# A fused adapter-FFN kernel: the low parts of its tile loop are made on VectorE instead of GpSimd

## The chip, the cores and the metric

The kernel runs on one core of a Trainium2 chip. The metric is device time in microseconds (us), the median of several executions. Before the change it is 327.85 us (three runs, 327.64 to 329.2).

## What is computed

For x of shape 8 x 128 x 512 in fp32 the reference computes two residual layers. The first is a gated feed-forward block with per-sample adapters, followed by a dense layer with adapters:

```python
gate = lora_add(einsum('bnh,fh->bnf', x, W_gate), x, A_gate, B_gate)
up   = lora_add(einsum('bnh,fh->bnf', x, W_up), x, A_up, B_up)
act  = silu(gate) * up                                   # F = 1376
down = lora_add(einsum('bnf,hf->bnh', act, W_down), act, A_down, B_down)
x    = x + down @ kernel + bias + adapter terms          # L0_ffn
y    = einsum('bsi,boi->bso', x, weight[adapter_ids])    # a weight per sample
x    = x + y @ W_base.T + b_base + top-2 expert adapters of y
```

## The kernel before

Tokens are handled in two halves of 4 samples (512 tokens each), one after the other (`h` = 0, 1). Within a half, the feature dimension F is cut into 11 tiles of 128 (`FT = 11`), and a loop over these tiles computes gate, up and the product, and adds the tile's part of down into four PSUM banks.

To keep fp32 accuracy TensorE works on pairs of a rounded "high" part and a "low" part (the whole minus the high part). Each product of two such numbers takes three matmuls: high x high, high x low, low x high (`three`, L889). So every operand is prepared twice: ScalarE rounds it (`rnd`, L458), and another engine subtracts (`sub`). Before the change GpSimd (`sub` at L409) makes the low parts of all weights: gate/up tiles (`split_gu`, 128x1024), down tiles with their small adapter slice (`split_wd`, 128x512 and 128x64), the constants of the later stages (`split_const`, 11 pieces of 128x512 in the first half only), and the expert weights (the loop that counts `l1_lo`). VectorE (`sub` at L667) makes those of activations and of the up-adapters.

Each engine has its own instruction stream, written out by hand in program order, and engines meet only at semaphores. In trip t, VectorE's `step(t)` (L737) does, in this order: extra work of the first half (adapter preparation), `product` (waits for silu and for the up projection of tile t), `split_b` (adapter rows of tile t+1), `rest_act` (low part of the activation, after ScalarE's `round_act`), then more extra work: in the first half `eff_out`, `fold` and `split_bd` in certain trips. ScalarE's `step(t)` rounds the gate/up tile t+1 first, then does silu, the down tile, the activation, and in the first half the constant of trip t (for t below 7 right behind the activation; from 7 on after VectorE's `fold`).

TensorE's stream (L935 on): gate and up of tile t+1 (`hidden`), the down adapter of tile t (`down_adapter`, which waits for `act_lo` and `wd_lo` of tile t), in the first half some small adapter matmuls, then `down` of tile t. Two places in the first half matter here: `turn_aeff(0)` at the start of trip 6 waits for `eff_ok` (VectorE's `eff_out` of step 6), and `turn_aeff(1)` at the start of trip 7 waits for `fold_ok` (VectorE's `fold` of step 7). In the first trip of the first half, `down_adapter` of tile 0 comes right after gate and up of tile 1. At the start of the second half TensorE runs `x_adapter`, the gate projection of the half's tile 0, and then `adapt_tile0`, which waits for `t_ok` (the low parts of the projected adapter inputs, on VectorE behind `split_x`, the four final additions of the first half at L881, and `split_b`).

SyncE's queue issues the loads in program order, and each waits until the buffer's previous user is done: gate/up for `gu_lo`, down for `wd_lo`, adapter rows for `b_ok`, constants for `c_lo`. There are two buffers of each.

Of the kernel before, what the change touches and what calls it, by code (L numbers as in the profile page):

```python
# [18 lines left out]
FT = -(-F // P)  # L19
PAIRS = (FT - 1) // 2  # L20
LORAS, RANK = 16, 16
# [16 lines left out]
HI, LO = 0, 1  # L38
# [3 lines left out]
def adaln_ffn_kernel(nc, lora_idx, expert_idx, xT, w_gu, w_d, a_gu, b_gu, a_d, b_d, smalls,  # L42
                     consts, lora_ab, shared_ab, l1_w, beff_out, outT):
    ctx = ExitStack()
    with ctx:
# [26 lines left out]
        def gu_tile(s, hl):  # L72
            return gu[:, s * 2048 + hl * 1024:s * 2048 + (hl + 1) * 1024]

        def wd_tile(s, hl):
            return da[:, s * 1024 + hl * 512:s * 1024 + (hl + 1) * 512]
# [27 lines left out]
        raw_gu = sb("gu_raw", [P, 2, 1024])  # L104
        raw_wd = sb("wd_raw", [P, 2, 512])
        raw_ad = sb("ad_raw", [P, NB, FT * RANK])
        ad_hl = sb("ad_hl", [P, 2, NB, 2, RANK], F32R)
# [278 lines left out]
        @block.gpsimd  # L386
        def _(pool):
            def make_constants():

                pool.wait_ge(table_ok, 1)  # L390
                pool.wait_ge(zeros_ok, 2)
                pool.wait_ge(gu_lo, 2)
                for t in (tdT, t_own):
                    nc.gpsimd.memset(f32(t[quarter(3), :]), 0.0).then_inc(quarter_ok, 1)
                pool.wait_ge(quarter_ok, 2)
                nc.gpsimd.memset(ident[:, :], 0.0).then_inc(ident0, 1)
                pool.wait_ge(ident0, 1)
                nc.gpsimd.affine_select(out=ident[:, :], in_=ident[:, :], compare_op=ALU.not_equal, fill=1.0, base=0,
                                        pattern=[[-1, P]], channel_multiplier=1).then_inc(ident_ok, 1)
                for e in range(EXPERTS):  # L400
                    nc.gpsimd.memset(expert_no[:, :].rearrange("p (n e) -> p n e", e=EXPERTS)[:, :, e:e + 1],
                                     float(e)).then_inc(nums_ok, 1)

            nc.gpsimd.memset(table[:, 0:1], 0.0).then_inc(table_ok, 1)

            for t in (tT[0], tT[1]):
                nc.gpsimd.memset(f32(t[:, :]), 0.0).then_inc(zeros_ok, 1)

            def sub(out_, whole, hi):  # L409
                return nc.gpsimd.tensor_tensor(out_, whole, f32(hi), ALU.subtract)  # L410

            def split_gu(t, s):
                pool.wait_ge(gu_hi, t + 1)
                sub(gu_tile(s, LO), raw_gu[:, s, :], gu_tile(s, HI)).then_inc(gu_lo, 1)

            def split_wd(t, f, s):
                pool.wait_ge(wd_hi, t + 1)
                sub(ad_hl[:, s, :, LO, :], raw_ad[:, :, f * RANK:(f + 1) * RANK], ad_hl[:, s, :, HI, :])
                sub(wd_tile(s, LO), raw_wd[:, s, :], wd_tile(s, HI)).then_inc(wd_lo, 1)

            def split_const(f, s):
                pool.wait_ge(c_hi, f + 1)
                sub(c_hl[:, LO, f * 512:(f + 1) * 512], raw_c[:, s, :], c_hl[:, HI, f * 512:(f + 1) * 512]).then_inc(c_lo, 1)

            def split_a(h):
                for g in range(2):
                    pool.wait_ge(a_hi, 2 * h + g + 1)
                    sub(a_part(g, LO), twice(raw_a[:, :, g * RANK:(g + 1) * RANK]), a_part(g, HI)).then_inc(a_lo, 1)


            for c in range(HC):
                last = c == HC - 1
                cols = slice(c * 2 * P, (c + 1) * 2 * P)
                pool.wait_ge(gu_hi if last else w0_hi, 1 if last else c + 1)
                sub(gu_tile(0, LO)[:, cols], raw_gu[:, 0, cols], gu_tile(0, HI)[:, cols]).then_inc(gu_lo if last else w0_lo, 1)
            for h in range(HALVES):
                split_gu(FT * h + 1, 1)
                if h == 0:
                    make_constants()
                for t in range(FT):  # L440
                    if 0 < t < FT - 1:
                        split_gu(FT * h + t + 1, (t + 1) % 2)
                    split_wd(FT * h + t, t, t % 2)
                    if h == 0:
                        split_const(t, t % 2)

                for b in range(NB):
                    for c in range(HC):
                        pool.wait_ge(l1_hi, (NB * h + b) * HC + c + 1)
                        cols = slice(c * 512, (c + 1) * 512)  # L450
                        sub(l1_tile(b, LO)[:, cols], ring[:, b % 2, cols], l1_tile(b, HI)[:, cols]).then_inc(l1_lo, 1)
                if h + 1 < HALVES:
                    split_a(h + 1)
                    split_gu(FT * (h + 1), 0)

        @block.scalar
        def _(act_e):
# [208 lines left out]
        def _(dve):  # L666
# [9 lines left out]
            def split_x(h):  # L676
                for c in range(HC):
                    dve.wait_ge(x_hi, HC * h + c + 1)
                    sub(xw[:, LO, c, :], ring[:, 0, c * 512:(c + 1) * 512], xw[:, HI, c, :]).then_inc(x_lo, 1)

            def split_b(t, s):
                dve.wait_ge(b_hi, t + 1)
                lo_in_rows(b_fin[:, s].rearrange("p k g n -> p (k g n)"),
                           raw_b[:, s].rearrange("p k g n -> p (k g n)")).then_inc(b_ok, 1)
# [8 lines left out]
            def rest_act(t, s):  # L693
                dve.wait_ge(act_hi, t + 1)
                sub(act_tile(s, LO), act, act_tile(s, HI)).then_inc(act_lo, 1)
# [6 lines left out]
            for h in range(HALVES):  # L702
                t0 = FT * h
                if h == 0:
                    dve.wait_ge(small_in, 16)
                split_b(t0, 0)

                for g in range(2):
                    dve.wait_ge(t_hi, 4 * h + 2 * (g + 1))
                    for q in range(2):  # L710
                        sub(own_block(tT[g], q, LO), own_tokens(X, q, g), own_block(tT[g], q, HI),
                            LORA_SCALE).then_inc(t_ok, 1)

                def eff_split(p):
                    dve.wait_ge(la_hi, p + 1)
# [19 lines left out]
                    sub(bd_fin[lower, :, part], stage[lower, :, part], bd_fin[lower, :, part]).then_inc(bd_ok, 1)  # L735

                def step(t):  # L737
                    if h == 0 and FIRST_PART <= t - 1 < FIRST_PART + PARTS:
                        eff_split(t - 1 - FIRST_PART)
                    if h == 0 and FIRST_FOLD < t <= FIRST_FOLD + 2:  # L740
                        q = t - FIRST_FOLD - 1
                        dve.wait_ge(aeff_hi, q + 1)
                        sub(a_eff[:, :, :, LO, q, :], turned(X), a_eff[:, :, :, HI, q, :]).then_inc(aeff_lo, 1)
                    product(t0 + t, first=h == 0 and t == 0)
                    if t < FT - 1:
                        split_b(t0 + t + 1, (t + 1) % 2)
                    rest_act(t0 + t, t % 2)
                    if h == 0 and t == 1:
                        nc.vector.tensor_tensor(g_full.rearrange("p (b r) -> p b r", r=R_HALF),
                                                g_raw.unsqueeze(2).to_broadcast([P, 2 * B, R_HALF]),  # L750
                                                rank_raw.unsqueeze(1).to_broadcast([P, 2 * B, R_HALF]),
                                                ALU.mult).then_inc(gm_full, 1)
                    if h == 0 and t == 2:
                        dve.wait_ge(gm_full, 1)
                        dve.wait_ge(gm_hi, 1)
                        sub(gm[:, LO, :, :].rearrange("p n m -> p (n m)"), g_full,
                            gm[:, HI, :, :].rearrange("p n m -> p (n m)")).then_inc(gm_lo, 1)
                    if h == 0 and FIRST_PART <= t - 1 < FIRST_PART + PARTS:
                        eff_out(t - 1 - FIRST_PART)
                    if h == 0 and t == 5:  # L760
                        dve.wait_ge(sh_hi, 1)
                        sub(sb_stack[quarter(1), :], xt[quarter(1), 0, :], sb_stack[quarter(1), :]).then_inc(sh_ok, 1)
                        dve.wait_ge(sh_hi, 2)
                        sub(sa_stack[quarter(2), :], xt[quarter(2), 1, :], sa_stack[quarter(2), :]).then_inc(sh_ok, 1)
                    if h == 0 and t >= KERNEL_AT:
                        fold(t - KERNEL_AT)
                    if FIRST_BD < t <= FIRST_BD + HC:
                        split_bd(t - FIRST_BD)
# [106 lines left out]
                    hw_turned(b)  # L875
                if h + 1 < HALVES:
                    split_x(h + 1)

                for m in range(HC):
                    dve.wait_ge(pe_exp, HC * h + m + 1)  # L880
# [349 lines left out]
```

## Time and profile before

| what | value |
|---|---|
| median of three runs | 327.85 us |
| the profiled execution's own time | 328.94 us |
| its span, first to last instruction | 327.2 us |
| TensorE busy | 315.8 us, 97% of the span |
| VectorE busy | 138.6 us, 42% |
| ScalarE busy | 152.7 us, 47% |
| GpSimd busy | 153.0 us, 47% |
| granted TensorE clock | 1.0 throughout |

The busy share of the bottleneck says little by itself; what matters is where TensorE waits, and how long before TensorE's need each operand is ready. For that the timelines of the single engines are laid beside each other. "PEld" is the weight load that goes ahead of each matmul; its start shows when TensorE was free to go on.

### The profile page before, as it was taken

The numbers are of one execution on the slowest core, as the hardware profiler recorded it, in microseconds if no ns is written. First come the engines' busy times: TensorE is split into PE (matmuls) and PEld (weight loads), VectorE is DVE, ScalarE is ACT, GpSimd is POOL, SyncE is SP. The second block draws the span as 40 slices with busy tenths as digits, with TensorE's granted clock in tenths as the row PEclk, the third lists the DMA queues.
The fourth block names the chain that finished last, engine by engine and source line by source line (L and its number), as shares of the span: only waits on it lengthen the run. The fifth ranks groups of instructions, "written<-read, shape, count | busy, mean of one in ns | idle before, by whom it ended". The sixth has DMA issues, their size and how long they took to land.

```text
span 327.2 us, 4679 instructions
## 1 busy us (share of the span) xinstructions
PE 315.8 (97%) x1608; PEld 261.9 (80%) x1608; DVE 138.6 (42%) x234; ACT 152.7 (47%) x293; POOL 153.0 (47%) x133
## 2 busy tenths in 40 slices
PE   6699999999999999899999999999999999989995
PEld 4488888888888888779888888888888888867984
DVE  1466574485343342454845411222333314063553
ACT  5465655364444346665255623432444325477210
POOL 4359773456266317854504444344433410985100
PEclk9999999999999999999999999999999999999999
DMA  6776966676946203749912244456536400550003
GB/s 186 238 225 225 301 212 214 200 251 145 228 158 256 89 0 130 238 148 227 231 71 75 103 145 160 160 173 159 142 101 190 204 0 14 179 193 2 0 2 128
DMA packets 28727, 49.94 MB, mean 153 GB/s; under 512 B 4032, under 2 KB 16320, under 8 KB 27424
## 3 DMA queue, kind: packets, MB, share of 16 engines
q1 hardware_dynamic: 27264, 45.98, 45.9%
q10 hardware_dynamic: 1440, 3.67, 3.5%
q8 instruction: 13, 0.21, 0.3%
q14 instruction: 10, 0.08, 0.1%
HBM read 46.49 MB, written 3.15 MB: 152 GB/s over the span
## 4 chain that ended last, share of the span: by engine, by line
PE 91%; DVE 4%; DMA 2%; ACTq 1%; ACT 1%; issue 0%; DVEq 0%
PE ps_z L887 35%; PE ps_up L887 22%; PE ps_gate L887 21%; PE ps_x L887 6%; PE ps_td L887 5%; DMA ring<-in_xT 2%; DVE da_hl L669 2%; DVE x_res L793 1%; DVE x_res L881 1%; ACTq L229 0%; ACTq L225 0%; ACT da_hl L459 0%; PE ps_td L1112 0%; PE ps_x L1112 0%; PE ps_gate L1112 0%; PE ps_up L1112 0%
## 5 line engine op out<-in xcount | busy, mean ns | idle before, releaser
L410 POOL TENSOR_TENSOR gu_hl<-gu_raw,gu_hl 128x1024 fp32r<-128x1024 f32 (+1 forms) x25 | 54.9, 2197 | 45.9 <-ACT gu_hl L459 45.8
L887 PE MATMUL ps_z<-da_hl 128*128 128x512 f32 x264 | 64.4, 391 | 0.0
L887 PE MATMUL ps_up<-x_hl,gu_hl 128*128 128x512 f32 x252 | 61.5, 392 | 0.0
L887 PE MATMUL ps_gate<-x_hl,gu_hl 128*128 128x512 f32 x252 | 61.0, 391 | 0.0
L887 PEld LDWEIGHTS ps_z<-da_hl 128*128 128x128 f32 x264 | 49.4, 188 | 10.9
L691 DVE TENSOR_TENSOR silu_act<-ps_up,silu_act 128x512 f32<-128x512 f32 x21 | 14.5, 692 | 100.8 <-PE ps_up L887 96.1
L887 PEld LDWEIGHTS ps_gate<-x_hl,gu_hl 128*128 128x128 f32 x252 | 46.9, 188 | 9.9 <-issue 0.2
L887 PEld LDWEIGHTS ps_up<-x_hl,gu_hl 128*128 128x128 f32 x252 | 45.8, 188 | 9.1
L500 ACT ACTIVATE silu_act<-ps_gate 128x512 f32<-128x512 f32 x21 | 12.6, 598 | 52.7 <-PE ps_gate L887 52.7
L459 ACT ACTIVATE da_hl<-silu_act 128x512 fp32r<-128x512 f32 x22 | 13.9, 634 | 40.9 <-DVE silu_act L691 40.9
L410 POOL TENSOR_TENSOR ad_hl<-ad_raw,ad_hl 128x64 fp32r<-128x64 f32 x22 | 7.9, 357 | 53.4 <-ACT da_hl L459 53.3
L410 POOL TENSOR_TENSOR da_hl<-wd_raw,da_hl 128x512 fp32r<-128x512 f32 x22 | 28.9, 1314 | 0.0
L459 ACT ACTIVATE gu_hl<-gu_raw 128x1024 fp32r<-128x1024 f32 (+1 forms) x25 | 23.7, 946 | 8.1 <-DMA gu_raw<-in_w_gu 5.7
L410 POOL TENSOR_TENSOR const_hl<-x_res,const_hl 128x512 fp32r<-128x512 f32 x11 | 14.9, 1353 | 21.5 <-ACT const_hl L459 21.5
L410 POOL TENSOR_TENSOR gu_hl<-ring,gu_hl 128x512 fp32r<-128x512 f32 x16 | 20.1, 1285 | 7.4 <-ACT gu_hl L459 7.4
L887 PE MATMUL ps_z<-x_hl,const_hl 128*128 128x512 f32 x96 | 22.7, 392 | 0.0
L887 PEld LDWEIGHTS ps_z<-x_hl,const_hl 128*128 128x128 f32 x96 | 17.7, 188 | 3.5
L674 DVE SCALAR_TENSOR_TENSOR b_stack<-b_stack,smalls,b_raw 128x512 fp32r<-128x512 f32 x22 | 20.0, 911 | 0.8 <-ACT b_stack L459 0.8
L410 POOL TENSOR_TENSOR x_hl<-ring,x_hl 128x512 fp32r<-128x512 f32 x8 | 10.1, 1288 | 15.5 <-ACT x_hl L459 15.5
L669 DVE TENSOR_TENSOR da_hl<-silu_act,da_hl 128x512 fp32r<-128x512 f32 x22 | 15.3, 697 | 2.2 <-ACT da_hl L459 1.4
L887 PE MATMUL ps_z<-gu_hl,da_hl 128*128 128x512 f32 x48 | 13.5, 409 | 2.4 <-DVE da_hl L669 2.2
L459 ACT ACTIVATE b_stack<-b_raw 128x512 fp32r<-128x512 f32 x22 | 13.7, 623 | 0.9 <-DMA b_raw<-in_b_gu 0.9
(175 smaller groups left out, 455.1 us busy)
## 6 DMA issues: line engine op xcount, KB each, us to landing
gu_raw<-in_w_gu SPq DMA_DIRECT2D x21, 512.0 KB, 5.0
ring<-in_l_w SPq DMA_DIRECT2D x8, 1024.0 KB, 4.9
b_raw<-in_b_gu SPq DMA_DIRECT2D x88, 64.0 KB, 3.1
wd_raw<-in_w_d SPq DMA_DIRECT2D x22, 256.0 KB, 2.9
x_res<-in_consts SPq DMA_DIRECT2D x11, 256.0 KB, 3.3
ring<-in_lora_ab SPq DMA_DIRECT2D x4, 512.0 KB, 6.8
stage<-in_b_d SPq DMA_DIRECT2D x32, 64.0 KB, 3.0
b_own<-beff_out SPq DMA_DIRECT2D x16, 128.0 KB, 6.1
```

The costliest lines, as they stand in the source:

```text
L410: return nc.gpsimd.tensor_tensor(out_, whole, f32(hi), ALU.subtract)
L459: return nc.scalar.activation(out_, in_, ACT.Copy, scale=scale)
L500: nc.scalar.activation(sg, (G0 if first else G)[:, :], ACT.Silu).then_inc(silu_ok, 1)
L669: return nc.vector.tensor_tensor(out_, whole, f32(hi), ALU.subtract)
L674: return nc.vector.scalar_tensor_tensor(hi, f32(hi), lo_row[:, 0:1], raw, ALU.mult, ALU.add)
L691: nc.vector.tensor_tensor(act, (U0 if first else U)[:, :], sg, ALU.mult).then_inc(prod_ok, 1)
L793: nc.vector.scalar_tensor_tensor(xt[:, c, :], O[c][:, :], bias[:, 0, c:c + 1], xt[:, c, :], ALU.add, ALU.add).then_inc(x1_ok, 1)
L881: nc.vector.scalar_tensor_tensor(xt[:, m, :], Z[m][:, :], bias[:, 1, m:m + 1], xt[:, m, :], ALU.add, ALU.add).then_inc(fin_ok, 1)
L887: return nc.tensor.matmul(out_, w, m, start=start, stop=stop, skip_group_check=True)
```

## The change

`split_gu` and `split_wd` leave GpSimd's stream and enter VectorE's. GpSimd keeps the four pieces of the very first gate/up tile, the constants, the expert weights and the adapters of the second half. In VectorE's `step(t)`, `split_gu` of tile t+1 is put first, and `split_wd` of tile t between `split_b` and `rest_act`. The second tile of each half and the first tile of the second half get places of their own: ahead of the first `split_b`, behind the `t_ok` low parts, and behind `split_x` and ahead of the final additions.

```diff
 (GpSimd)
             for h in range(HALVES):
-                split_gu(FT * h + 1, 1)
                 if h == 0:
                     make_constants()
                 for t in range(FT):
-                    if 0 < t < FT - 1:
-                        split_gu(FT * h + t + 1, (t + 1) % 2)
-                    split_wd(FT * h + t, t, t % 2)
                     if h == 0:
                         split_const(t, t % 2)
...
                 if h + 1 < HALVES:
                     split_a(h + 1)
-                    split_gu(FT * (h + 1), 0)
 (VectorE)
+            def split_gu(t, s):
+                dve.wait_ge(gu_hi, t + 1)
+                sub(gu_tile(s, LO), raw_gu[:, s, :], gu_tile(s, HI)).then_inc(gu_lo, 1)
+
+            def split_wd(t, f, s):
+                dve.wait_ge(wd_hi, t + 1)
+                sub(ad_hl[:, s, :, LO, :], raw_ad[:, :, f * RANK:(f + 1) * RANK], ad_hl[:, s, :, HI, :])
+                sub(wd_tile(s, LO), raw_wd[:, s, :], wd_tile(s, HI)).then_inc(wd_lo, 1)
...
                 if h == 0:
+                    dve.wait_ge(gu_lo, 1)
+                    split_gu(1, 1)
                     dve.wait_ge(small_in, 16)
                 split_b(t0, 0)
...
+                if h:
+                    split_gu(t0 + 1, 1)
...
                 def step(t):
+                    if 0 < t < FT - 1:
+                        split_gu(t0 + t + 1, (t + 1) % 2)
...
                     product(t0 + t, first=h == 0 and t == 0)
                     if t < FT - 1:
                         split_b(t0 + t + 1, (t + 1) % 2)
+                    split_wd(t0 + t, t, t % 2)
                     rest_act(t0 + t, t % 2)
...
                 if h + 1 < HALVES:
                     split_x(h + 1)
+                    split_gu(FT * (h + 1), 0)
```

## Rows read from the trace of the kernel before

**Rows 1.** The page, part 1: busy us, share of the span, instructions

```profile
PE 315.8 (97%) x1608; PEld 261.9 (80%) x1608; DVE 138.6 (42%) x234; ACT 152.7 (47%) x293; POOL 153.0 (47%) x133
```

**Rows 2.** The chain that ended last, second half: start, us, what

```profile
186.11 2.75 PE ps_z L887 x12
188.86 2.96 PE ps_gate L887 x14
...
195.28 2.75 PE ps_z L887 x12
```

**Rows 3.** Groups of instructions, shapes apart: busy us, mean ns, idle before

```profile
L410 POOL TENSOR_TENSOR gu_hl<-gu_raw,gu_hl 128x1024 fp32r<-128x1024 f32 x21 | 51.5, 2453 | 39.0 <-ACT gu_hl L459 39.0
L410 POOL TENSOR_TENSOR da_hl<-wd_raw,da_hl 128x512 fp32r<-128x512 f32 x22 | 28.9, 1314 | 0.0
L855 DVE TENSOR_TENSOR comb<-comb,top 128x64 f32<-128x64 f32 x2 | 0.5, 225 | 0.1
```

**Rows 4.** Timeline of VectorE, first trips: start us, us, engine, line, operation

```profile
22.22 0.69 DVE L691 TENSOR_TENSOR silu_act<-ps_z,silu_act 128x512 f32<-128x512 f32 x1 [1.73 <-ACT silu_act L500]
22.83 0.74 DVE L674 SCALAR_TENSOR_TENSOR b_stack<-b_stack,smalls,b_raw 128x512 fp32r<-128x512 f32 x1
23.62 0.69 DVE L669 TENSOR_TENSOR da_hl<-silu_act,da_hl 128x512 fp32r<-128x512 f32 x1
...
26.17 2.24 DVE L674 SCALAR_TENSOR_TENSOR b_stack<-b_stack,smalls,b_raw 128x512 fp32r<-128x512 f32 x1
...
36.18 0.68 DVE L669 TENSOR_TENSOR da_hl<-silu_act,da_hl 128x512 fp32r<-128x512 f32 x1
```

**Rows 5.** Timeline of GpSimd, first trips

```profile
24.18 1.30 POOL L410 TENSOR_TENSOR const_hl<-x_res,const_hl 128x512 fp32r<-128x512 f32 x1 [2.22 <-ACT const_hl L459]
25.44 2.42 POOL L410 TENSOR_TENSOR gu_hl<-gu_raw,gu_hl 128x1024 fp32r<-128x1024 f32 x1
...
36.26 1.75 POOL L410 TENSOR_TENSOR const_hl<-x_res,const_hl 128x512 fp32r<-128x512 f32 x1 [0.55 <-ACT const_hl L459]
```

**Rows 6.** Timeline of ScalarE, first trip: the activation, then the constant

```profile
22.95 0.64 ACT L459 ACTIVATE da_hl<-silu_act 128x512 fp32r<-128x512 f32 x1 [0.24 <-DVE silu_act L691]
23.49 0.62 ACT L459 ACTIVATE const_hl<-x_res 128x512 fp32r<-128x512 f32 x1
```

**Rows 7.** Timeline of TensorE's weight loads, first trips

```profile
24.72 0.31 PEld L887 LDWEIGHTS ps_td<-da_hl,ad_hl 128*128 128x128 f32 x2
...
27.93 0.53 PEld L887 LDWEIGHTS ps_gate<-x_hl,gu_hl 128*128 128x128 f32 x3 [0.16 <-issue]
```

**Rows 8.** Timeline of VectorE, first half, steps 6 and 7

```profile
75.15 0.69 DVE L691 TENSOR_TENSOR silu_act<-ps_up,silu_act 128x512 f32<-128x512 f32 x1 [2.69 <-PE ps_up L887]
...
77.15 0.69 DVE L724 COPY eff<-ps_x 128x512 f32<-128x512 f32 x1
...
88.21 0.68 DVE L730 TENSOR_TENSOR x_res<-ps_x,x_res 128x512 f32<-128x512 f32 x1
```

**Rows 9.** Timeline of GpSimd, first half, step 6: the constant

```profile
77.11 1.29 POOL L410 TENSOR_TENSOR const_hl<-x_res,const_hl 128x512 fp32r<-128x512 f32 x1 [1.58 <-ACT const_hl L459]
```

**Rows 10.** Timeline of TensorE's weight loads: both transposes, then second half's adapter

```profile
79.27 0.59 PEld L981 LDWEIGHTS ps_x<-ident,eff 128*128 128x128 f32 x4
...
89.17 0.59 PEld L981 LDWEIGHTS ps_x<-ident,eff 128*128 128x128 f32 x4
...
176.02 0.41 PEld L887 LDWEIGHTS ps_gate<-t_gate,b_stack 128*128 128x128 f32 x2
```

**Rows 11.** Timeline of VectorE, start of the second half

```profile
171.11 2.72 DVE L881 SCALAR_TENSOR_TENSOR x_res<-ps_z,smalls,x_res 128x512 f32<-128x512 f32 x4
...
174.52 0.86 DVE L670 SCALAR_TENSOR_TENSOR t_gate<-ps_x,t_gate 32x256 fp32r<-32x256 f32 x2
```

**Rows 12.** Waits of SyncE's queue: us in total, times, longest us

```profile
SPq L259 <- POOL da_hl L410: 51.6, 18, 5.2
```

**Rows 13.** The page, part 6: DMA issues, KB each, median us to landing

```profile
gu_raw<-in_w_gu SPq DMA_DIRECT2D x21, 512.0 KB, 5.0
```

**Rows 14.** Groups of instructions: low parts of the first layer's result, VectorE

```profile
L669 DVE TENSOR_TENSOR da_hl<-x_res,da_hl 128x512 fp32r<-128x512 f32 x8 | 8.7, 1111 | 0.1
```

More of the change, by code:

```diff
@@ L410, in sub @@
                 return nc.gpsimd.tensor_tensor(out_, whole, f32(hi), ALU.subtract)
[L412 to L419, printed above, removed]
             def split_const(f, s):
```

## The prediction, made before the changed kernel was run

> **What bounds the kernel now.** I read the shares first: TensorE is busy 97% of the span, VectorE and GpSimd under half [rows 1]. Then the chain that ended last: inside the tile loop it stays on TensorE, each piece begins where the last ended, and a trip of the second half takes 195.28 - 186.11 = 9.17 us [rows 2]. So nothing GpSimd does in the loop is on the path, and the question is only one of order: which operand that TensorE takes with little to spare is made later once VectorE has more ahead of it. I looked for these places by laying VectorE's timeline beside the starts of TensorE's weight loads.
>
> **What is removed.** GpSimd loses 21 gate/up low parts (51.5 us), 22 down low parts (28.9 us) [rows 3] and 22 adapter slices. No TensorE stall goes with them, so their removal is worth 0. VectorE gets faster where it had to wait for them: `split_b` takes 0.74 us alone and 2.24 us behind a gate/up low part [rows 4]. That relief too lies in slack.
>
> **What VectorE pays for one of each.** A 128x512 subtraction takes 0.69 us, of which the last 0.08 us overlap the next one, so it moves what stands behind it by 0.60 to 0.61 (22.83 - 22.22) [rows 4]. A 128x64 one takes 0.225 us [rows 3]; so 448 columns cost 0.465 us, about 1.04 ns each, and 1024 columns take 0.69 + 0.53 = 1.22 us, moving the rest by 1.13 to 1.15. The down tile and its slice together move it by 0.60 + 0.15 = 0.75. Per trip that is some 1.9 us in 9.17: VectorE has the room.
>
> **Where VectorE and GpSimd exclude each other.** The 2.24 us `split_b` began at 26.17, while GpSimd's gate/up part ran from 25.44 to 27.86; it ended at 28.41, 0.55 after GpSimd's [rows 4, 5]. The other way round, GpSimd's constant at 36.26 took 1.75 instead of 1.30 us because VectorE had begun a subtraction at 36.18 [rows 4, 5]: it went on at about 36.72. So two such instructions never overlap, and whoever asks while the other holds is next. GpSimd keeps the constants of the first half, and these now meet a longer run of VectorE subtractions. Call P the start of `product`. In the first trip P = 22.22 and the constant starts at 24.18 = P + 1.96, set by ScalarE's activation and constant [rows 5, 6], neither of which moves. VectorE's new order: `split_b` at P + 0.61, slice at P + 1.27, down tile at P + 1.42, `rest_act` at P + 2.02. The down part lets go about 0.55 us after its start, at P + 1.97 to 1.99. GpSimd asks at P + 1.96 and is waiting then; `rest_act` asks 0.06 us later. So I take it that the constant goes first and `rest_act` ends at about 24.2 + 1.30 + 0.55 = 26.05 instead of 24.31. It is the same in step 6: 75.15 + 1.96 = 77.11 [rows 8, 9].
>
> The Trainium skill (SBUF — State Buffer, "Who interferes with whom") says that a VectorE instruction with two SBUF inputs and a GpSimd instruction reading SBUF exclude each other for the whole instruction, and that issue order decides. By that rule GpSimd, issued 0.06 us earlier, goes first and the price below is 1.38 us; were the order the other way, 0.25. The trace agrees with exclusion (28.41 against 27.86); no pair in it is as close as 0.06 us.
>
> **The four places where TensorE is late.** A weight load may slip by about 0.12 us at no cost where it runs 0.22 ahead of its matmul: the one at 27.93 idled 0.16 us and the chain shows no loss [rows 7].
> - *Down adapter of tile 0.* Its weight load starts at 24.72 with only 0.12 us of lead [rows 7]. `rest_act` now ends at 26.05 to 26.1: **+1.38**. If `rest_act` went ahead of the constant it would end at 24.92 and cost 0.25. These are both ends.
> - *First transpose, trip 6.* `rest_act` ends at 78.40 + 0.55 = 78.95, the copy behind it (0.69 us [rows 8]) at 79.57; TensorE wants it at 79.27 [rows 10]. Less the free slip: **+0.21**, between 0 (VectorE first) and 0.33.
> - *Second transpose, trip 7.* The constant of this step comes after `fold`, so there is no collision; `fold` moves by 0.6 to 0.75, its start from 88.21 to about 88.85, its end to 89.53 [rows 8]. TensorE wants it at 89.17 [rows 10]: 0.39 less the slip, **+0.27**, between 0.1 and 0.45.
> - *Start of the second half.* The low part of tile 0 now stands between `split_x` and the final additions, so the additions move from 171.11 by 1.13, and the low parts of `t_gate` end at 174.52 + 0.86 + 1.13 = 176.51 [rows 11]. TensorE wants them at 176.02 [rows 10]: 0.53 less the slip, **+0.41**, between 0.2 and 0.6.
>
> None of the four can be a gain, since in each the operand was ready and TensorE was not.
>
> **What is covered.** In all other trips `rest_act` is wanted only after the next gate and up and a down, a whole trip after its `product`, and moves by at most 0.75 + 1.3 us. `split_gu` stands ahead of `product` and waits for ScalarE's rounding, but ScalarE itself rounds that tile ahead of the silu that `product` waits for, so no new wait stands in front of `product`. The same holds for the down tile and `rest_act`. The second half's second tile is split by 176.51 + 0.9 + 1.2 = 178.6; TensorE wants it when up of the first is done, near 179.5 (below). SyncE's queue: a down load waits for `wd_lo`, today 51.6 us in 18 waits [rows 12], and the next gate/up load stands behind it. `wd_lo` now comes 0.61 + 0.66 + 0.15 + 0.69 = 2.1 us after the end of up. Add 0.4 for issuing and 5.0 for landing [rows 13]: 7.5 us, against 9.17 until ScalarE takes that tile; behind that TensorE has most of another trip. The load of the second half's third gate/up tile waits for the split of its first, which now ends at 171.11 + 1.2 = 172.3 [rows 11]; it lands near 177.5, and ScalarE takes it when up of the first tile is done, some 3.5 us after the adapter's weight load at 176.02 [rows 10], about 179.5. Price 0, with 1.7 us of cover at ScalarE; what lies beyond is a rival.
>
> **Sum.** 1.38 + 0.21 + 0.27 + 0.41 = 2.27 us. Against the profiled execution's own 328.94 us (span 327.2 and 1.7 around it) this gives 331.2. That execution was 1.1 us above the median of the runs; at the median 327.85 + 2.27 = **330.1 us**, 0.7% slower. The bounds of the terms give 329.5 to 330.8 for this case.
>
> **Rivals.**
> - *VectorE goes first.* `rest_act` gets in ahead of the constant: 0.25 + 0 + 0.27 + 0.41 = 0.93, so 328.8 us. For it: only 0.06 us separates them, and my pitches are good to about that. Against: the constant is already waiting when the down part lets go, and a slower slice would favour it further. Chance 0.22.
> - *The loads fall behind.* If landings of gate/up tiles stretch from 5.0 beyond 6.7 us, ScalarE waits; were the whole cover of TensorE used up in a few trips, each would cost its excess. Three trips of 1 us on top of the sum: 333 us. Against: the cover behind ScalarE. Chance 0.10.
> - *Faster.* In the stage after the loop, TensorE does wait for VectorE, and there eight low parts take 1.11 us where 0.69 would do, as GpSimd's expert weights hold them up [rows 14]: 8 x 0.42 = 3.4 us. If GpSimd, free of the loop, were through with those weights before the stage begins, up to 3.4 us would go: 324.5 us. The point is whether GpSimd's lateness starts these; by the code GpSimd waits there for ScalarE's rounding (`l1_hi`), which does not move. Chance 0.05.
> - *No change.* All four places have slack that I have not seen: 327.9 us. Chance 0.06. The Trainium skill (GPSIMD Engine Reference, "Engine selection") prefers VectorE for elementwise work as about twice as fast with two inputs. The rows agree (2.45 against an estimated 1.22 us), but off the path this is worth 0, which ends here.
>
> **How the numbers follow.** The forecast has the remaining 0.57. About 0.5% (1.64 us) is what a measurement of this kernel can tell from no change. Slower by more: the forecast nearly whole and the loads, 0.65. Within: VectorE first, no change, the forecast's lower edge, 0.30. Faster: 0.05. The range 328.4 to 331.4 holds the forecast and the first rival; no change, faster and most of the loads are out (0.19).
>
> **What would show it.** Right: a weight load of the down adapter near 26.1 with about 1.4 us idle ahead of it, and a `rest_act` of some 1.8 us beside the constant in steps 0 to 6; idle of 0.2 to 0.5 us ahead of both transposes and ahead of the second half's first adapter. Wrong: `rest_act` of 0.69 us at 24.2 (the first rival); TensorE waiting for ScalarE's gate/up rounding (the loads); 0.69 us low parts in the stage after the loop (faster). A trip of the second half that is not 9.17 us would upset the whole argument.

## The result and the profile after

The changed kernel takes 329.82 us (median of 20 executions, 328.70 to 332.70); the kernel before, on the same chip, 327.84 us (20 executions, 327.08 to 329.82). The ratio is 1.0071, 95% [1.0057, 1.0085]: 0.7% slower, or 2.3 us of 327.84, with 1.9 to 2.8 by the interval. The two medians are 1.98 us apart. Forecast were 2.27 us.

The profiled execution of the changed kernel took 328.70 us with a span of 326.9 us, at a granted clock of 0.998. That is a little less than the 328.94 us of the one before, because its first x and weights landed earlier: its first `product` starts at 19.87 us, against 22.22 [rows 4]. That is not the change's doing: an execution of the kernel before with another edit ("The stage after the loop" below) starts it at 19.84. So spans don't compare here. I take another measure, from the start of the first `product` to the start of the last four additions, and call it the **loop measure**. These are the additions of the kernel before, then of the changed one, on VectorE's timeline:

```profile
321.86 2.79 DVE L881 SCALAR_TENSOR_TENSOR x_res<-ps_z,smalls,x_res 128x512 f32<-128x512 f32 x4 [2.56 <-PE ps_z L887]
```

```profile
321.61 2.79 DVE L884 SCALAR_TENSOR_TENSOR x_res<-ps_z,smalls,x_res 128x512 f32<-128x512 f32 x4 [2.55 <-PE ps_z L890]
```

Before: 321.86 - 22.22 = 299.64 us. After: 321.61 - 19.87 = 301.74 us, that is +2.10. It is one execution of each; a second one of the changed kernel, further down, gives +2.22, so tenths of a microsecond are uncertain. All loop measures below are against this one execution of the kernel before.

Part 1 of the changed kernel's page; [rows 1] answers to it:

```profile
PE 316.7 (97%) x1608; PEld 261.8 (80%) x1608; DVE 169.9 (52%) x299; ACT 152.5 (47%) x293; POOL 65.4 (20%) x68
```

Its groups of VectorE by shape (busy us, mean ns, idle before); [rows 3, 14] answer to them:

```profile
L655 DVE TENSOR_TENSOR gu_hl<-gu_raw,gu_hl 128x1024 fp32r<-128x1024 f32 x21 | 25.6, 1220 | 2.2 <-ACT gu_hl L445 2.0
L655 DVE TENSOR_TENSOR da_hl<-silu_act,da_hl 128x512 fp32r<-128x512 f32 x22 | 22.8, 1037 | 0.0
L655 DVE TENSOR_TENSOR da_hl<-wd_raw,da_hl 128x512 fp32r<-128x512 f32 x22 | 15.1, 685 | 0.0
L655 DVE TENSOR_TENSOR da_hl<-x_res,da_hl 128x512 fp32r<-128x512 f32 x8 | 8.7, 1110 | 0.1
```

GpSimd's busy time fell from 153.0 to 65.4 us, and VectorE's rose by 31 us only. A subtraction costs half there: the moved gate/up and down parts take 25.6 + 15.1 us instead of 51.5 + 28.9 [rows 3]. The rest is that VectorE's own instructions now run beside fewer of GpSimd's: `split_b` takes 0.74 us in the mean where it took 0.91. The exception is the second line: `rest_act` takes 1.04 us in the mean, and 0.69 alone. The last line has not moved at all [rows 14]. The chain in the second half (start, us, what) has a trip of 195.04 - 185.86 = 9.18 us, as before [rows 2]:

```profile
185.86 2.75 PE ps_z L890 x12
188.61 2.96 PE ps_gate L890 x14
...
195.04 2.75 PE ps_z L890 x12
```

The first trip of the changed kernel on VectorE's timeline, then on GpSimd's (start us, us); [rows 4, 5] answer to them:

```profile
19.87 0.69 DVE L686 TENSOR_TENSOR silu_act<-ps_z,silu_act 128x512 f32<-128x512 f32 x1 [1.72 <-ACT silu_act L486]
20.48 0.74 DVE L660 SCALAR_TENSOR_TENSOR b_stack<-b_stack,smalls,b_raw 128x512 fp32r<-128x512 f32 x1
21.14 0.22 DVE L655 TENSOR_TENSOR ad_hl<-ad_raw,ad_hl 128x64 fp32r<-128x64 f32 x1
21.28 0.69 DVE L655 TENSOR_TENSOR da_hl<-wd_raw,da_hl 128x512 fp32r<-128x512 f32 x1
21.88 1.78 DVE L655 TENSOR_TENSOR da_hl<-silu_act,da_hl 128x512 fp32r<-128x512 f32 x1
```

```profile
21.84 1.28 POOL L410 TENSOR_TENSOR const_hl<-x_res,const_hl 128x512 fp32r<-128x512 f32 x1 [5.81 <-ACT const_hl L445]
```

With P = 19.87 the constant starts at P + 1.97 and `rest_act` at P + 2.01. The constant runs undisturbed, 1.28 us, and `rest_act` ends 1.78 us after its start.

The four weight loads that were to be late (PEld's timeline; the bracket is the idle time ahead); [rows 7, 10] answer to them:

```profile
23.72 0.30 PEld L890 LDWEIGHTS ps_td<-da_hl,ad_hl 128*128 128x128 f32 x2 [1.27 <-DVE da_hl L655]
...
78.61 0.42 PEld L984 LDWEIGHTS ps_x<-ident,eff 128*128 128x128 f32 x4 [0.43 <-issue]
...
88.69 0.42 PEld L984 LDWEIGHTS ps_x<-ident,eff 128*128 128x128 f32 x4 [0.42 <-DVE x_res L729]
...
175.93 0.30 PEld L890 LDWEIGHTS ps_gate<-t_gate,b_stack 128*128 128x128 f32 x2 [0.65 <-issue]
```

All four idle, by 1.27, 0.43, 0.42 and 0.65 us. Before, none of them did [rows 7, 10].

### The profile page after: what moved, and what is told of

The parts are those of the page before. It is cut to its first block and busy times, and to the rows that moved or that the text cites. A ratio compares the mean times of both kernels' runs of the same rounds, so it can differ in the third digit from the quotient of the medians.

```text
span 326.9 us, 4680 instructions
## 1 busy us (share of the span) xinstructions
PE 316.7 (97%) x1608; PEld 261.8 (80%) x1608; DVE 169.9 (52%) x299; ACT 152.5 (47%) x293; POOL 65.4 (20%) x68
## 5 line engine op out<-in xcount | busy, mean ns | idle before, releaser
L410 POOL TENSOR_TENSOR const_hl<-x_res,const_hl 128x512 fp32r<-128x512 f32 x11 | 14.2, 1294 | 88.7 <-ACT const_hl L445 88.7
L655 DVE TENSOR_TENSOR gu_hl<-gu_raw,gu_hl 128x1024 fp32r<-128x1024 f32 x21 | 25.6, 1220 | 2.2 <-ACT gu_hl L445 2.0
L655 DVE TENSOR_TENSOR da_hl<-silu_act,da_hl 128x512 fp32r<-128x512 f32 x22 | 22.8, 1037 | 0.0
L660 DVE SCALAR_TENSOR_TENSOR b_stack<-b_stack,smalls,b_raw 128x512 fp32r<-128x512 f32 x22 | 16.3, 743 | 0.0
L655 DVE TENSOR_TENSOR da_hl<-wd_raw,da_hl 128x512 fp32r<-128x512 f32 x22 | 15.1, 685 | 0.0
L890 PE MATMUL ps_td<-da_hl,ad_hl 128*128 128x512 f32 x44 | 13.9, 397 | 1.1 <-DVE da_hl L655 1.1
```

What stands on the lines that cost most here:

```text
L655: return nc.vector.tensor_tensor(out_, whole, f32(hi), ALU.subtract)
L660: return nc.vector.scalar_tensor_tensor(hi, f32(hi), lo_row[:, 0:1], raw, ALU.mult, ALU.add)
L890: return nc.tensor.matmul(out_, w, m, start=start, stop=stop, skip_group_check=True)
```

## The experiments

Two things had to be told apart: that the time goes by the **order** of a few instructions on VectorE, and that it goes by the **amount** of work there. Then each of the four places was to be priced by itself. The diffs are against the changed kernel unless they say otherwise.

**The down part ahead of `product`.** `split_wd` keeps its work and moves up, so that `rest_act` stands where it stood before the change.

```diff
+                    split_wd(t0 + t, t, t % 2)
                     product(t0 + t, first=h == 0 and t == 0)
                     if t < FT - 1:
                         split_b(t0 + t + 1, (t + 1) % 2)
-                    split_wd(t0 + t, t, t % 2)
                     rest_act(t0 + t, t % 2)
```

> Edit: the changed kernel, but VectorE makes the down tile's low part right ahead of the product instead of between the adapter rows and the activation's low part. Order theory: the work is the same, but three of the four late places go (down adapter of tile 0 with 1.4 us, both transposes with 0.2 and 0.3 us), since the activation's low part starts 0.75 us earlier and no longer meets the constant. Only the start of the second half is left: before + 0.4, about 328.2 us. Rival (amount theory: VectorE has 31 us more to do, or the loads arrive later, wherever the work stands): as the changed kernel, 329.8 us.

Measured: 327.99 us, ratio 1.0009 [0.9992, 1.0025], loop measure +0.42. This is `rest_act` in all trips (shortest, median, longest ns) and, from PEld, the down adapter and the second half's start:

```profile
L655 DVE TENSOR_TENSOR da_hl<-silu_act,da_hl x22: 691/693/694, 22.5 to 269.0; 128x512 fp32r<-128x512 f32 x22
```

```profile
23.66 0.31 PEld L890 LDWEIGHTS ps_td<-da_hl,ad_hl 128*128 128x128 f32 x2
...
175.50 0.30 PEld L890 LDWEIGHTS ps_gate<-t_gate,b_stack 128*128 128x128 f32 x2 [0.66 <-issue]
```

The same 65 subtractions are on VectorE, and the loss is gone but for the second half's start. So it is order, not amount. The 0.66 us of idle that are left cost 0.42 in the loop measure.

**The second half's first tile split early.** Its `split_gu` moves from behind `split_x` to behind the routing, where VectorE has time.

```diff
             routing()
+                if h + 1 < HALVES:
+                    split_gu(FT * (h + 1), 0)
...
                     split_x(h + 1)
-                    split_gu(FT * (h + 1), 0)
```

> Edit: the changed kernel, but the low part of the second half's first gate/up tile stands behind the routing, where VectorE idles 1.7 us, instead of ahead of the four final additions. Order theory: the idle ahead of the second half's first adapter (0.65 us of weight-load idle in the profile of the changed kernel) is gone, and nothing else: the changed kernel less 0.4, about 329.4 us. Rival: unchanged, 329.8 us, if that idle is made up later.

Measured: 328.87 us, 1.0047 [1.0030, 1.0064], loop measure +0.53. Against the changed kernel's 1.0071 that is 0.8 us less, where 0.4 was expected; the two intervals overlap. PEld, then VectorE and GpSimd in trips 0 and 2 (start us, us):

```profile
23.33 0.30 PEld L891 LDWEIGHTS ps_td<-da_hl,ad_hl 128*128 128x128 f32 x2 [0.17 <-DVE da_hl L655]
...
174.95 0.41 PEld L891 LDWEIGHTS ps_gate<-t_gate,b_stack 128*128 128x128 f32 x2
```

```profile
22.60 0.68 DVE L655 TENSOR_TENSOR da_hl<-silu_act,da_hl 128x512 fp32r<-128x512 f32 x1
...
34.88 0.69 DVE L655 TENSOR_TENSOR da_hl<-silu_act,da_hl 128x512 fp32r<-128x512 f32 x1
```

```profile
22.55 1.88 POOL L410 TENSOR_TENSOR const_hl<-x_res,const_hl 128x512 fp32r<-128x512 f32 x1 [5.11 <-ACT const_hl L445]
...
35.22 1.49 POOL L410 TENSOR_TENSOR const_hl<-x_res,const_hl 128x512 fp32r<-128x512 f32 x1 [4.88 <-ACT const_hl L445]
```

The second half starts without idle, as meant. What was not expected is in the first trip: VectorE went first, though it starts 0.05 us after GpSimd. `rest_act` takes 0.68 us, the constant 1.88, and the down adapter idles 0.17 us where it idled 1.27. The edit touches nothing there. (This execution, at 327.85 us, is the fastest of the twelve, so its first trip doesn't account for the median.) Trips 1 and 2 were no near meetings after that: in trip 2 the constant came 0.34 us behind `rest_act`. In the changed kernel's profile all seven meetings, the starts 0.04 to 0.06 us apart, went to the constant.

**Both edits.** 

> Edit: the two reorderings together. Order theory: all four late places are gone and the time is that of the kernel before, 327.8 us (within 0.3), although VectorE does all the moved work. Rival (amount theory): 329.8 us; a mixture would lie between.

Measured: 327.83 us, 1.0007 [0.9987, 1.0027], loop measure -0.10. None of the four weight loads idles; two of them, from PEld:

```profile
23.99 0.31 PEld L891 LDWEIGHTS ps_td<-da_hl,ad_hl 128*128 128x128 f32 x2
...
175.20 0.41 PEld L891 LDWEIGHTS ps_gate<-t_gate,b_stack 128*128 128x128 f32 x2
```

With these four places mended the moved work neither costs nor brings anything that can be told from zero; the interval is -0.4 to +0.9 us.

**The constant waits for `rest_act`.** In GpSimd's `split_const`:

```diff
+                pool.wait_ge(act_lo, f + 1)
```

> Edit: the changed kernel, but GpSimd's constant of a trip waits until the activation's low part of that trip is done, so the two can't meet. Lock theory: the activation's low part takes 0.69 us in all first-half trips; the down adapter of tile 0 waits about 0.2 us instead of 1.4, the first transpose not at all; the changed kernel less 1.3 to 1.5, about 328.4 us. Rival: the 1.1 us more of that instruction come from something else (bank or buffer), it keeps taking 1.8 us and the time stays at 329.8 us.

Measured: 328.43 us, 1.0019 [1.0001, 1.0037], loop measure +0.87. PEld at the down adapter, then GpSimd's first constant (the bracket is the idle time ahead):

```profile
24.45 0.30 PEld L891 LDWEIGHTS ps_td<-da_hl,ad_hl 128*128 128x128 f32 x2 [0.17 <-DVE da_hl L656]
```

```profile
24.55 1.30 POOL L410 TENSOR_TENSOR const_hl<-x_res,const_hl 128x512 fp32r<-128x512 f32 x1 [6.79 <-DVE da_hl L656]
```

Nothing of VectorE's order is changed; only GpSimd can't go first. The idle at the down adapter falls from 1.27 to 0.17 us, and the first transpose no longer idles; 0.42 us at the second and 0.66 us at the second half's start are left. So those two places lose time by the meeting with the constant (all but the 0.17 us), the other two by VectorE's longer stream alone.

**Only gate/up moved, and only down moved.** In the first, `split_wd` and its call go back to GpSimd; in the second, `split_gu` and its calls do. Core of the first:

```diff
 (GpSimd)
+                    split_wd(FT * h + t, t, t % 2)
 (VectorE)
-                    split_wd(t0 + t, t, t % 2)
```

> Edit: the kernel before with only the gate/up low parts moved to VectorE; the down tile and its slice stay on GpSimd. Order theory: of the four late places only the start of the second half remains, + 0.4 us: 328.1 us. Rival (amount theory: 26 of the 41 us moved are here, so some 60% of the loss): 329.0 us.

> Edit: the kernel before with only the down tile's low part and its slice moved to VectorE. Order theory: the down adapter of tile 0 (1.4 us where the constant goes ahead of the activation's low part, 0.2 where it doesn't) and the two transposes (0.4 and 0.4 us of weight-load idle); no idle ahead of the second half's first adapter: before + 0.9 to 1.9, near 329.4 us. Rival (amount theory: 15 of the 41 us): 328.4 us.

Measured: only gate/up 328.52 us, 1.0029 [1.0010, 1.0048], loop measure +0.37; only down 329.67 us, 1.0058 [1.0036, 1.0080], +2.13. PEld of the first, then of the second:

```profile
175.77 0.30 PEld L890 LDWEIGHTS ps_gate<-t_gate,b_stack 128*128 128x128 f32 x2 [0.65 <-issue]
```

```profile
24.89 0.30 PEld L887 LDWEIGHTS ps_td<-da_hl,ad_hl 128*128 128x128 f32 x2 [1.27 <-DVE da_hl L663]
...
80.25 0.42 PEld L981 LDWEIGHTS ps_x<-ident,eff 128*128 128x128 f32 x4 [0.86 <-issue]
...
177.00 0.41 PEld L887 LDWEIGHTS ps_gate<-t_gate,b_stack 128*128 128x128 f32 x2
```

By time, only down moved speaks against the amount theory (328.4 us forecast, and even the lower end of the interval is 1.2 us above the kernel before). For only gate/up moved the interval, 0.3 to 1.6 us, holds both the 0.4 of the order theory and the 1.2 of the other (329.0 us). There the idle weight loads decide: the gate/up parts, two thirds of the moved work, make only the second half's start late; the down part makes the other three places late. The two losses add up to more than that of the whole change (0.37 + 2.13 against 2.10), and the excess is at one place. The first transpose idles 0.86 us here and 0.43 in the changed kernel. `product` of step 6 began some 0.4 us later against TensorE in this execution; why is open.

**The stage after the loop.** Against the kernel before: VectorE takes one of the four expert weights from GpSimd, in the stage where TensorE waits for VectorE's low parts (the faster rival's place).

```diff
 (GpSimd)
-                for b in range(NB):
+                for b in (0, 1, 3):
+                    if b == 3:
+                        pool.wait_ge(l1_lo, (NB * h + 3) * HC)
 (VectorE)
+                dve.wait_ge(l1_lo, (NB * h + 2) * HC)
+                for c in range(HC):
+                    dve.wait_ge(l1_hi, (NB * h + 2) * HC + c + 1)
+                    cols = slice(c * 512, (c + 1) * 512)
+                    sub(l1_tile(2, LO)[:, cols], ring[:, 0, cols], l1_tile(2, HI)[:, cols]).then_inc(l1_lo, 1)
```

> Edit: the kernel before, but the third expert weight's low parts (four per half) are made on VectorE behind the low parts of the first layer's result, instead of on GpSimd beside them. This prices the prediction's faster rival. Lock theory: those eight low parts on VectorE fall from 1.11 to 0.69 us each, TensorE's waits for them (6.6 us in all) shrink by up to 3.4 us: 324.5 us. Rival: ScalarE's rounding between them, or the third weight's later low parts, takes the place of the lock and little changes: 327.5 us.

Measured: 324.38 us, 0.9914 [0.9893, 0.9935], loop measure -3.02. The group of the eight low parts, and who waits for them (us, times, longest):

```profile
L671 DVE TENSOR_TENSOR da_hl<-x_res,da_hl 128x512 fp32r<-128x512 f32 x8 | 5.5, 685 | 0.3
```

```profile
PEld ps_z L894 <- DVE da_hl L671: 0.8, 2, 0.4
PE ps_z L894 <- DVE da_hl L671: 0.5, 2, 0.3
```

Each takes 0.685 us in place of 1.11 [rows 14]; 8 x 0.425 = 3.4 us was the bound, 3.0 came.

**This and both edits on the changed kernel.** 

> Edit: the changed kernel with both reorderings (down tile ahead of the product, the second half's first tile behind the routing) and with the third expert weight's low parts on VectorE as in the run beside it. Order and lock theories together: the same gain as there, 324.5 us, with GpSimd left with constants and three expert weights. Rival: VectorE, with more ahead of it, gives some of that back: 326 us.

Measured: 324.66 us, 0.9923 [0.9900, 0.9947], loop measure -3.05. This and the run ahead of it are both faster than either kernel, and their intervals don't tell them apart: with the order mended, it makes no difference that can be seen here on which engine the loop's low parts are made.

**The constant always first.** In VectorE's step, ahead of `rest_act`:

```diff
+                    if h == 0 and t < KERNEL_AT:
+                        dve.wait_ge(c_lo, t + 1)
```

> Edit: the changed kernel, but in the first half VectorE's activation low part waits until GpSimd's constant of that trip is done, so GpSimd goes first in every execution. Theory (which of the two goes first, 0.05 us apart, is settled anew in each execution, and the changed kernel mostly has the constant ahead): weight load of tile 0's down adapter idle 1.3 to 1.4 us in every profile; 329.9 to 330.1 us, that is the kernel with the constant held back plus 1.3 to 1.5, and the changed kernel at or a little below it. Rival: the order makes less than 0.7 us of difference and the changed kernel's loss lies elsewhere.

**The changed kernel again, and the early split again**, both without another edit, to see whether who goes first is the edit's doing.

> Edit: none, the changed kernel again, for another profile and more times on the same chip as the run beside it. Theory: 329.8 us, with some first-half trips in which the activation's low part takes 0.69 us instead of 1.8; the two transposes and the start of the second half idle as before. Rival: always 1.8 us in all seven trips.

> Edit: none, the changed kernel with the second half's first tile behind the routing, again. It came out 0.95 us below the changed kernel, where 0.4 was expected; its profile had VectorE ahead of the constant in the first three trips. Theory: 0.4 us below the changed kernel beside it, between that and 1.5 in executions where VectorE goes first. Rival: 0.95 us again, so the early split itself is worth more than 0.4.

Measured: constant first 330.05 us, 1.0095 [1.0064, 1.0126], loop measure +2.49, idle at the down adapter 1.45 us; changed again 329.31 us, 1.0080 [1.0045, 1.0116], +2.22; early split again 329.09 us, 1.0054 [1.0034, 1.0073], +1.63. PEld at the down adapter, of constant first and then of the early split again:

```profile
24.82 0.30 PEld L892 LDWEIGHTS ps_td<-da_hl,ad_hl 128*128 128x128 f32 x2 [1.45 <-DVE da_hl L655]
```

```profile
24.50 0.30 PEld L891 LDWEIGHTS ps_td<-da_hl,ad_hl 128*128 128x128 f32 x2 [1.27 <-DVE da_hl L655]
```

Constant first has the time that was expected. Its idle of 1.45 us is above the expected 1.3 to 1.4, and its loop measure is 2.49 - 0.87 = 1.62 us above that of the kernel in which the constant waits, against 1.3 to 1.5: behind the semaphore `rest_act` ends 0.72 us after the constant, in the changed kernel 0.54. What the early split itself is worth stays unsure: against the changed kernel beside it 0.22 us by the medians, 0.59 by the loop measures and 0.85 by the ratios, whose intervals overlap. Expected were 0.4, and 0.95 by the rival. VectorE, then GpSimd, in the first two trips of the changed kernel's second profile:

```profile
22.36 1.79 DVE L655 TENSOR_TENSOR da_hl<-silu_act,da_hl 128x512 fp32r<-128x512 f32 x1
...
27.21 0.68 DVE L655 TENSOR_TENSOR da_hl<-silu_act,da_hl 128x512 fp32r<-128x512 f32 x1
```

```profile
22.32 1.28 POOL L410 TENSOR_TENSOR const_hl<-x_res,const_hl 128x512 fp32r<-128x512 f32 x1 [5.44 <-ACT const_hl L445]
27.15 2.22 POOL L410 TENSOR_TENSOR const_hl<-x_res,const_hl 128x512 fp32r<-128x512 f32 x1 [3.55 <-ACT const_hl L445]
```

GpSimd starts first in both trips, by 0.04 and by 0.06 us. In the first the constant goes first, in the second `rest_act`. And the early split, where VectorE had gone first in trip 0, had the constant first in all seven this time, with 1.27 us of idle at its down adapter. So who goes first is not fixed by the program. I counted the near meetings of five profiles (two of the changed kernel, two of the early split, one of only down moved): in 32 of them GpSimd starts 0.04 to 0.06 us ahead, and in 2 of these VectorE went first all the same. One of the two fell on trip 0, where it matters; there the constant went first in four profiles of five. The two profiles of the early split idle alike at the transposes and the second half's start, so they price that one meeting: 1.63 - 0.53 = 1.10 us in the loop measure, and 1.27 - 0.17 = 1.10 in the idle time.

## Why the prediction was right, and where it was not

- **The bound** (TensorE, 9.17 us a trip): held, 9.18.
- **VectorE's costs**: 1.22 us for 1024 columns, 0.685 for the down tile, 0.22 for the slice, and `rest_act` at P + 2.01 against P + 2.02 as worked out. Right.
- **The removal is worth 0**: only gate/up moved gave no gain, nor did both edits together with all the work moved.
- **Down adapter, +1.38**: the weight load slipped from P + 2.50 [rows 4, 7] to P + 3.85, by 1.35, of which 1.27 were idle. Against the case of VectorE first it costs 1.10, where the two ends of the prediction were 1.13 apart. The size was right to about 0.1; how much of the last 0.17 us of idle reaches the end, no run shows by itself.
- **The step that failed** is the reason given for "I take it that the constant goes first": that GpSimd is waiting already when the down part lets go, and so is next. It went first in 30 of 32 such meetings, and in 2, at the same distance, VectorE did. So the forecast's order and the first rival's are not two possible kernels, as the chances of 0.57 and 0.22 treat them, but two outcomes of one. At trip 0, which sets the time, it was four to one, too few to give odds. As the constant mostly goes first, the median came out near the forecast's sum.
- **Transposes, +0.21 and +0.27**: their idle was 0.43 and 0.42, against 0.33 and 0.39 before the slip was taken off. Together with the down adapter's 0.17 they make up the +0.53 of the early split's first execution, so the two cost 0.36 to 0.53 against 0.48 forecast. How that divides is less sure: of the 0.87 with the constant held back, 0.37 to 0.42 are the second half's start, which leaves 0.45 to 0.50 for the second transpose and the same 0.17. That would put the first transpose under 0.1, where 0.21 was forecast, but differences of single executions are hardly known better than that. That the first transpose's is the meeting's (gone when the constant waits) and the second's is not, held too.
- **Second half's start, +0.41**: idle 0.65 us, above the 0.2 to 0.5 given as the sign, and 0.37 to 0.42 in the loop measure where it is alone. The forecast idle of 0.53 was 0.12 short, and the free slip was taken as 0.12 where some 0.25 were free. The two errors cancel, so that this term came out is luck.
- **The sum**: 1.38 + 0.21 + 0.27 + 0.41 = 2.27; measured +2.10 and +2.22 in two profiles, 1.98 us by the medians and 2.3 by the ratio.
- **The working has small slips.** Its own times give 79.57 - 79.27 = 0.30, not 0.33; 89.53 - 89.17 = 0.36, not 0.39; 176.51 - 176.02 = 0.49, not 0.53; and 26.05 to 26.1 less 24.72 is 1.33 to 1.38. By these, less the slip where it was taken off, the sum is 2.12 to 2.17. The time between VectorE's end and the weight load, 0.06 us at the down adapter (23.66 to 23.72), would make up such a difference, but the prediction has no such term. And its bounds add up to 330.6 at the top, not 330.8.
- **The absolute sign "near 26.1"** missed: the load came at 23.72, as that execution began its loop 2.35 us earlier. It should have been given as P + 3.85.

**The loads** did not fall behind. In the changed kernel the load of the second half's third gate/up tile goes out at 171.65 (172.3 forecast), and ScalarE takes that tile at 180.81 (179.5 forecast) without waiting for a transfer (timelines of SyncE's queue and of ScalarE); down loads wait 58.7 us in 17 waits, against 51.6 in 18 (SyncE's waits: us, times, longest) [rows 12]:

```profile
171.65 0.35 SPq L246 DMA_DIRECT2D gu_raw<-in_w_gu  x1
```

```profile
180.81 1.05 ACT L445 ACTIVATE gu_hl<-gu_raw 128x1024 fp32r<-128x1024 f32 x1
```

```profile
SPq L259 <- DVE da_hl L655: 58.7, 17, 5.2
```

**The faster rival** had its place and price right (3.0 of 3.4 us), and this change doesn't touch it: its eight low parts stay at 1.11 us, as GpSimd being free in the loop doesn't bring its expert weights ahead of that stage. Only taking one of them away did.

**No change** fell with the four idle times.

## What to carry to other kernels

Where TensorE bounds a loop, work that moves from one helper engine to another is priced not by its amount but by what now stands ahead of each operand that TensorE takes with no slack; here 65 moved instructions cost some 2 us at four places, and moving two lines up or out of the way gave it back. Look for such places where the pattern breaks (first trip, one-off steps, start of the next half), as the steady trips have a whole trip of cover. Where two engines that exclude each other ask within 0.06 us, price both orders and write the order out with a semaphore or with distance, as profiles of the same kernel can show either.

## What was not expected of the hardware

- VectorE's two-input subtraction and GpSimd's exclude each other as before (1.78 against 0.69 us, or 1.88 and 2.22 against 1.28). But with recorded starts 0.04 to 0.06 us apart and always in the same order, the later starter got in first in 2 of 32 meetings. The Trainium skill (SBUF — State Buffer, "Who interferes with whom") says that issue order decides who blocks; the exclusion agrees with these rows, and at this distance the recorded order of starts does not settle it. What does, the records don't show.
- The changed kernel's executions spread over 4.0 us (328.70 to 332.70), those of the kernel before beside it over 2.7 (327.08 to 329.82), and those with the down part ahead of `product`, 12 where the others are 20, over 1.7 (327.28 to 329.01). Meetings that now and then go the other way would make a few executions faster, not slower, so they don't make the upper part of that spread; what does stays open.
- How far a weight load may slip at no cost isn't one number: of 0.65 us idle at the second half's start 0.37 to 0.42 reached the end, so about 0.25 were free, where the 0.16 us idle of [rows 7] had led me to 0.12.
